# Attention layers on eight cores: banks of their own for the four score groups, and the engines' lists of work in another order

**Profile.** One profiled execution on the slowest core, in us unless ns is written; L12 is line 12 of the kernel. 1 busy time (PEld: TensorE's weight loads), 2 busy tenths in 40 slices (PEclk: granted clock), 3 DMA queues, 4 the chain that ended last, 5 costly groups with the idle time before them and its releaser, 6 DMA issues.

```text
span 991.7 us, 27749 instructions; the slowest of 8 cores (987.1 to 991.7 us)
## 1 busy us (share of the span) xinstructions
PE 833.0 (84%) x11244; PEld 691.5 (70%) x11244; DVE 603.9 (61%) x1365; ACT 664.5 (67%) x1866; POOL 465.6 (47%) x598
## 2 busy tenths in 40 slices
PE   3676667764799998899998999989999899989976
PEld 2554555552577877778877887778787778777866
DVE  2234443332577667866777667787768676767751
ACT  1344443331577787787789777887798779877771
POOL 0000001112776557755665566587556665666520
PEclk9999999996799999999999999999999999999997
DMA  8601100000000002230002500041202220121000
GB/s 261 188 3 47 61 29 3 4 3 3 1 2 2 1 1 71 64 129 2 2 1 87 176 2 1 1 128 45 91 2 86 94 84 2 44 84 52 6 7 6
DMA packets 11700, 46.44 MB, mean 47 GB/s; under 512 B 2096, under 2 KB 3888, under 8 KB 9648
## 3 DMA queue, kind: packets, MB, share of 16 engines
q1 hardware_dynamic: 11568, 44.61, 14.0%
HBM read 44.21 MB, written 0.39 MB: 45 GB/s over the span
## 4 chain that ended last, share of the span: by engine, by line
PE 36%; ACT 29%; DVE 4%; issue 4%; POOL 1%; DMA 1%; POOLq 0%; DVEq 0%; ACTq 0%
ACT pr L1061 14%; PE st L889 8%; PE mm L778 6%; PE st L865 4%; PE st L856 4%; PE tt L791 3%; ACT pT L993 3%; ACT L1061 2%; PE dd L841 2%; PE vv L889 2%; ACT xnT L993 2%; PE pt L824 2%; ACT sq L1021 2%; PE st L808 2%; PE dd L889 1%
## 5 line engine op out<-in xcount | busy, mean ns | idle before, releaser
L686 POOL TENSOR_TENSOR turned<-raw,rotl 128x256 f32<-128x256 f32 x184 | 135.9, 756 | 138.1 <-issue 89.2
L778 PE MATMUL mm<-wq_high,x_high 128*128 128x512 f32 x280 | 127.2, 454 | 4.1 <-POOL x_low L660 2.9
L1061 ACT ACTIVATE pr<-st,nb,qn 128x128 f32<-128x128 f32 x264 | 118.2, 498 | 1.6 <-DVE nb L1244 1.3
L242 POOL TENSOR_SCALAR xa<-hT 128x20 f32<-128x20 f32 x64 | 15.7, 276 | 212.5 <-DVE hT L371 212.5
L263 PE MATMUL gates<-wh,hT 128*32 128x192 f32 x1152 | 63.1, 337 | 61.5 <-DVE hT L371 61.5
L778 PE MATMUL mm<-wq_low,x_high 128*128 128x512 f32 x280 | 113.2, 404 | 0.0
L778 PE MATMUL mm<-wq_high,x_low 128*128 128x512 f32 x280 | 113.1, 404 | 0.0
L1199 DVE TENSOR_TENSOR qk<-raw,rotl 128x512 f32<-128x512 f32 x92 | 72.2, 784 | 24.1 <-ACT raw L993 24.1
L263 PEld LDWEIGHTS gates<-wh,hT 128*32 128x32 f32 x1152 | 31.1, 111 | 77.4 <-DVE hT L371 72.7
L313 ACT ACTIVATE state<-gates 128x192 f32<-128x192 f32 x72 | 23.8, 331 | 89.9 <-PE gates L263 89.9
L697 POOL TENSOR_TENSOR kn<-ss,power 128x8 f32<-128x8 f32 x48 | 81.3, 1694 | 4.0
(11 more groups left out here) (133 smaller groups left out, 2321.2 us busy)
## 6 DMA issues: line engine op xcount, KB each, us to landing
wq_stage<-in_Wqkv SPq DMA_DIRECT2D x36, 512.0 KB, 4.8
w<-in_W SPq DMA_DIRECT2D x6, 1408.0 KB, 7.0
wo<-in_Wo SPq DMA_DIRECT2D x6, 1024.0 KB, 7.0
w<-in_W SPq DMA_DIRECT2D x6, 768.0 KB, 5.4
xs<-in_steps_in SPq DMA_DIRECT2D x1, 1088.0 KB, 11.4
wx<-in_Wx SPq DMA_DIRECT2D x1, 1024.0 KB, 8.3
wh<-in_Wh SPq DMA_DIRECT2D x1, 1024.0 KB, 7.9
scales<-in_qk_scales SPq DMA_DIRECT2D x6, 128.0 KB, 14.3
```

The costliest lines, as they stand in the source:

```text
L686: ins = nc.gpsimd.tensor_tensor(dst[:, :, a, :], src[:, :, 1 - a, :], tab[:, :, a, :].broadcast_to([P, 8, HALF]), ALU.mult)
L778: ins = nc.tensor.matmul(mm[bank(y, c)][:, :], x_part[:, place, k, :], w_part[:, c, k, :], start=(k == 1 and n == 0), stop=(k == 0 and n = ...
L1061: ins = nc.scalar.activation(pr[:, q % 2, n * TILE:(n + 1) * TILE], columns(st_of[q], n), ACT.Exp, bias=nb[:, at:at + 1], scale=qn[:, x.b, ...
```

**Timings so far.**

| | before |
|---|---|
| median of 3 runs | 993.19 us (992.87 to 1062.62) |
| profiled execution, its time | 993.46 us |
| its span on the slowest core | 991.7 us (cores 987.1 to 991.7) |
| busy share of the span: PE, DVE, ACT, POOL | 84%, 61%, 67%, 47% |
| granted TensorE clock, by core | 0.974 to 0.978 |

**Task.**

```python
for i in range(DEPTH):          # 6
    x = attn_layer(shift_tokens(x), Wqkv[i], q_scale[i], k_scale[i], Wo[i]) + x
    x = ffn_layer(shift_tokens(x), ln_g[i], ln_b[i], W1[i], b1[i], W2[i], b2[i]) + x

def attn_layer(x, Wqkv, qs, ksc, Wo):
    q, k, v = jnp.split(x @ Wqkv, 3, -1)           # ... heads
    q, k = l2norm(q) * qs, l2norm(k) * ksc         # then rotary
    sim = jnp.einsum('bhwie,bhwje->bhwij', bq, bk2) * QK_SCALE   # own and previous window
    attn = jax.nn.softmax(jnp.where(mask, -jnp.finfo(sim.dtype).max, sim), -1)
    out = jnp.einsum('bhwij,bhwje->bhwie', attn, bv2)
    return out.reshape(b, n, INNER) @ Wo

def ffn_layer(x, g, bln, W1, b1, W2, b2):
    hg = layernorm(x, g, bln) @ W1 + b1
    a, gate = jnp.split(hg, 2, -1)
    return a * jax.nn.gelu(gate, approximate=False) @ W2 + b2
```

**Change tried.** The four score groups get banks of their own: st0, vv, st1 and dd. The seeds of groups 2 and 3 are written on VectorE at the end of the slot before, those of 0 and 1 on ScalarE. The values' two halves go to dd and pt. The probabilities and their transposes have four buffers each. In the FFN the first product's value columns 0 to 3 all go to dd (2 and 3 were in vv, with a product by zeros that closed that bank), and come ahead of gate columns 4 and 5. Scores of half 1 come ahead of the next tile's projections, and a part of the FFN's last product comes ahead of the scores of half 0. To make room in SBUF the final sum's buffer xo lies over a part of the scales and is loaded in the last layer.

```diff
-        pr = sb("pr", [P, 2, PIECE])
-        pT = sb("pT", [P, 2, PIECE])
+        pr = sb("pr", [P, 4, PIECE])
+        pT = sb("pT", [P, 4, PIECE])
...
-        st_of = [st[0], vv, st[1], st[0]]
+        st_of = [st[0], vv, st[1], dd]
+        values_in = [dd, pt]
...
-        U_ORDER = [2, 3, 4, 5, 0, 1]
+        U_ORDER = range(FCH)
...
 scores(x, h):
-                act_mask.wait(pe, x, 2 * h + 2)
+                (dve_mask if h else act_mask).wait(pe, x, 2)
...
 values(x, h):
                 if h == 0:
                     v_prev.wait(pe, x, 1)
-                else:
-                    act_dd.wait(pe, x, 1)
+                    act_st.wait(pe, x, 4)
...
 w1_val(x, j):
                 if j == 0:
-                    act_dd.wait(pe, x, 2)
-                bank, at = (st[1], j - 2) if j == 4 else (vv, j) if j >= 2 else (dd, j)
-                ins = w1_rows(bank, at, j, j in (0, 2), x.lo if j < 2 else 0)
-                if j == 3:
-
-                    ins = nc.tensor.matmul(columns(vv, 0, 2), zeros[:, 0:P], zeros[:, :], start=False, stop=True, skip_group_check=True)
+                    act_dd.wait(pe, x, 1)
+                bank, at = (st[1], 2) if j == 4 else (dd, j)
+                ins = w1_rows(bank, at, j, j == 0)
...
 TensorE's list:
             def slot(p, x, y, k):
+                w2_rows(p, 0)
+                qkv(k, 1, 1)
                 scores(x, 0)
                 turn_qk(x, 3)
-                w2_rows(p, 0)
+                qkv(k, 3, 1)
                 w2_rows(p, 1)
...
                 w2_rows(p, 2)
                 qkv(k, 5, 1)
-                qkv(k, 4, 1)
-                qkv(k, 4, 0)
                 qkv(k, 5, 0)
+                scores(x, 1)
                 qkv(y, 0, 1)
                 qkv(y, 0, 0)
                 qkv(y, 1, 1)
+                turn_p(x, 0)
                 qkv(y, 1, 0)
-                turn_p(x, 0)
-                scores(x, 1)
                 turn_p(x, 1)
+                qkv(y, 3, 1)
                 qkv(y, 2, 1)
                 qkv(y, 2, 0)
+                qkv(y, 3, 0)
+                turn_qk(k, 1)
+                turn_p(x, 2)
                 values(x, 0)
-                turn_qk(k, 1)
-                qkv(y, 3, 1)
-                qkv(y, 3, 0)
-                turn_p(x, 2)
                 turn_qk(k, 3)
                 turn_p(x, 3)
...
                 w1_gate(x, 3)
+                w1_val(x, 0)
+                w1_val(x, 1)
+                w1_val(x, 2)
+                w1_val(x, 3)
                 w1_gate(x, 4)
                 w1_gate(x, 5)
-                w1_val(x, 2)
-                w1_val(x, 3)
                 w1_val(x, 4)
                 qkv(y, 5, 0)
-                w1_val(x, 0)
-                w1_val(x, 1)
...
 ScalarE's gelu(x, j) and list:
                 elif j == 4:
-                    pe_val.wait(act, x, 3)
+                    pe_val.wait(act, x, 5)
...
                 gelu(x, 4)
+                gelu(x, 5)
                 mask_seed(y, 0)
                 mask_seed(y, 1)
-                gelu(x, 5)
                 take_v(y, 5)
                 split_w(y, slice(2, None))
-                mask_seed(y, 2)
...
 ScalarE's list after the exponentials:
+                square(y, 2)
                 take_turned(k, 1)
-                exp(x, 3, 2)
-                exp(x, 3, 3)
+                take_p(x, 2)
+                raw_copy(y, 2)
                 take_o(x, 0)
-                take_p(x, 2)
-                square(y, 2)
-                raw_copy(y, 2)
                 take_p(x, 3)
...
 VectorE's list:
-                mask_seed(x, 3)
...
+                mult(x, 0)
+                mult(x, 1)
                 mult(x, 2)
                 mult(x, 3)
-                fin_scale(y, 3)
                 mult(x, 4)
                 mult(x, 5)
+                mask_seed(y, 3)
                 split_w(y, slice(1, None))
-                mult(x, 0)
-                mult(x, 1)
+                mask_seed(y, 2)
```

More of the change, by code:

```diff
@@ L135 @@
     TILES.append(Tile(slot_number))
+assert all(t.feeds for t in TILES if t.asks)
 class Count:
@@ L434, in _, with layer_stage @@
                         dve.sem_inc(go, 1)
-def layer_stage(nc, sb0, sem0, xa, consts, weights, dram, out):
+def layer_stage(nc, sb0, sem0, xa, consts, weights, dram, own_x, out):
     with ExitStack() as ctx:
@@ L484, in layer_stage @@
         u = sb("u", [P, FCH, TILE])
-        zeros = sb("zeros", [P, 2 * TILE], mybir.dt.bfloat16)
+        zeros = sb("zeros", [P, TILE], mybir.dt.bfloat16)
         def pb(name):
@@ L492, in layer_stage @@
         st = [pb("st0"), pb("st1")]
-        cleared, bits_set, x0_in, edge_done, out_sum, stored = sem("cleared"), sem("bits_set"), sem("x0_in"), sem("edge_done"), sem("out_sum"), sem("stored")
+        cleared, bits_set, x0_in, edge_done, out_sum, stored, xo_in = sem("cleared"), sem("bits_set"), sem("x0_in"), sem("edge_done"), sem("out_sum"), sem("stored"), sem("xo_in")
         def pieces(tile):
@@ L518, in layer_stage @@
         pe_st, act_st = Count(sem("pe_st"), asked(4)), Count(sem("act_st"), asked(4))
-        act_mask = Count(sem("act_mask"), asked(4))
+        act_mask, dve_mask = Count(sem("act_mask"), asked(2)), Count(sem("dve_mask"), asked(2))
         pe_pt, act_pt = Count(sem("pe_pt"), fed(3, 4)), Count(sem("act_pt"), fed(1, 4))
@@ L558, in summed @@
         def summed(x):
-            return st[0] if x.feeds else pt
-        st_of = [st[0], vv, st[1], st[0]]
+            return st[0]
+        st_of = [st[0], vv, st[1], dd]
+        values_in = [dd, pt]
         def columns(bank, j, n=1):
@@ L637, in slot @@
                     sp.dma_start(w2_[:, :], W2[p.l + 1, :, :]).then_inc(w2_in, 16)
+                if x is not None and x.final and x.first_asks:
+                    rotl_in.wait(sp, x, 1, back=1)
+                    sp.dma_start(xo, own_x).then_inc(xo_in, 16)
                 if p is not None and p.final and p.feeds:
@@ L723, in slot @@
             def slot(p, x, y, k):
-                k_before(y)
                 table(k)
-                table(y)
                 turn(k, 1, 0)
@@ L729, in slot @@
                 turn(k, 3, 0)
+                k_before(y)
+                table(y)
                 turn(k, 3, 1)
                 norm(k, 1)
-                norm(k, 3)
                 turn(y, 0, 0)
                 turn(y, 0, 1)
+                norm(k, 3)
+                norm(y, 0)
                 turn(y, 1, 0)
                 turn(y, 1, 1)
-                norm(y, 0)
+                norm(y, 1)
                 turn(y, 2, 0)
-                norm(y, 1)
                 turn(y, 3, 0)
@@ L742, in slot @@
                 rstd(x)
+                norm(y, 2)
                 turn(y, 3, 1)
-                norm(y, 2)
                 norm(y, 3)
                 v_copy(y, 4)
-                v_copy(y, 5)
                 for tile in behind(y):
                     split_x(tile)
+                v_copy(y, 5)
             passes(slot)
@@ L758, in _ @@
             for scored in (*st, vv, dd):
-                ins = nc.tensor.matmul(scored[:, :].rearrange("p (g n) -> p g n", g=2), zeros[:, 0:P],
-                                       zeros[:, :].rearrange("p (o n) -> p o n", o=1).broadcast_to([P, 2, 2 * TILE]), start=True, stop=True)
+                ins = nc.tensor.matmul(scored[:, :].rearrange("p (g n) -> p g n", g=4), zeros[:, :],
+                                       zeros[:, :].rearrange("p (o n) -> p o n", o=1).broadcast_to([P, 4, TILE]), start=True, stop=True)
             ins.then_inc(bits_set, 1)
@@ L823, in turn_p @@
                 for n in range(HG):
-                    last_ins = nc.tensor.transpose(columns(pt, n), pr[:, q % 2, n * TILE:(n + 1) * TILE], ident[:, :])
+                    last_ins = nc.tensor.transpose(columns(pt, n), pr[:, q, n * TILE:(n + 1) * TILE], ident[:, :])
                 pe_pt.inc(last_ins)
@@ L840, in values @@
                             head, at = head_of(q, n), n * TILE + w * WINDOW
-                            last_ins = nc.tensor.matmul(dd[lo:lo + DHEAD, at:at + WINDOW], v[:, x.b, head * DHEAD:(head + 1) * DHEAD],
-                                                        pT[:, q % 2, at:at + WINDOW], start=True, stop=True, skip_group_check=True)
+                            last_ins = nc.tensor.matmul(values_in[h][lo:lo + DHEAD, at:at + WINDOW], v[:, x.b, head * DHEAD:(head + 1) * DHEAD],
+                                                        pT[:, q, at:at + WINDOW], start=True, stop=True, skip_group_check=True)
                 pe_dd.inc(last_ins)
@@ L852, in wo_first @@
                     act_st.wait(pe, x, 4)
-                    if not x.feeds:
-                        act_pt.wait(pe, x, 4)
                 for k in range(INNER // P // 2):
@@ L928, in slot @@
             def slot(p, x, y, k):
+                w2_rows(p, 0)
+                qkv(k, 1, 1)
                 scores(x, 0)
                 turn_qk(x, 3)
-                w2_rows(p, 0)
+                qkv(k, 3, 1)
```

(112 more changed lines are left out.)

**Effect.** The kernel now needs 3.1% more time.

| | before | after |
|---|---|---|
| median | 993.76 us | 1024.61 us |
| ratio, 95% interval | | 1.0307 (1.0293 to 1.0321) |
| span on the slowest core | 991.7 us | 1022.7 us |
| granted TensorE clock of that core (core 5 in both) | 0.975 | 0.978 |
| busy in the layers after 330 us: PE, DVE, ACT, POOL | 606, 464, 520, 389 us of 661 | 618, 493, 515, 380 us of 692 |

One of the four runs of each kernel (1062.62 and 1089.99 us) had one die in a slower state and is left out of the ratio.

What follows compares the result with a forecast made beforehand. TensorE and ScalarE were taken to set a slot of about 31 us in turns. A later start of the scores less what is given back left +0.7 us times 20 slots, +14 us; stated 1005 us, range 972 to 1032.

Steps and rivals of the forecast that it cites:

- delay of the scores: At the FFN's end: scores of half 0, and so the exponentials, start 1.0 to 1.3 us later in a slot.
- given back: In each slot: the dropped closing product and part of TensorE's 31 us of waits return about 0.4 us.
- 20 slots: Over the layers: the remaining loss of 0.7 us a slot was multiplied by 20, giving +14 us.
- early scores of half 1: Mid-slot: their maxima are ready long before ScalarE asks, but ScalarE was never idle for them; no size given.
- The strongest way to the other side: Freer order removes most TensorE waits and some layer-start idle time, late seeds hidden behind the moved product: near 970 us.
- the three waits it counted on: TensorE's waits before turning probabilities (20.0 us), for their scaling (5.4 us) and for the FFN's products (6.0 us).
- The wait of TensorE behind the seeds: Before the scores: seeds end about 2.0 us after value column 4, while TensorE has only 1.7 us of other work.
- a few us either way: At the layers' starts, with their loads of weights: time should change by a few us, up or down.

Runs made afterwards that it cites:

- the late FFN's end alone: Kernel before with only the changed order of value columns, gelu 4, two seeds and the last product's first part, no new banks or buffers: 1022.37 us, ratio 1.0291.

**Why the prediction was right in its direction and missed the size.**

The prediction was 1005 us (+12) with a range of 972 to 1032; the time was 1024.61 us (+31). "Slower by over 2%", which came, had a chance of 0.36, less than the 0.46 for a change within 2%. Its sum took a delay of the scores of 1.0 to 1.3 us a slot, less 0.4 us given back, so +0.7 us, times 20 slots. That makes +14 and 1007 us, 2 us over the 1005 that it states.

**The main cause.** A slot of this kernel is a closed loop: the FFN of one tile, the mask seeds and scores of the next, then its sixteen exponentials, its values and its FFN. Whatever delays the start of the scores is paid once in every inner slot. The change moved value columns 0 and 1 ahead of the three columns that gelu 4 waits for, put the mask seeds on ScalarE behind gelu 4 and 5, and put a part of the last product ahead of the scores. So the scores began 8.58 us after the turning of xn instead of 7.27 us, and the inner slot grew from 31.20 to 33.03 us. With only these moves made in the kernel before, and no new bank or buffer, it took 1022.37 us against 993.66 us. With the seeds alone put ahead of gelu 4 in the changed kernel it took 1016.23 us, and with the last product behind the scores as well 1009.16 us. In an inner slot the two gave 0.58 and 0.88 us of the scores' start back, so the larger share was the product, which waits for nothing there; the prediction named it without a size of its own.

**The step that ScalarE would gain nothing from early scores of half 1: right.** They now start about 5 us before VectorE comes to their maxima, because those stand behind the scaling of group 1 in VectorE's list, and ScalarE works without a gap up to the last exponential as before. In the kernel after, the scores of group 2 on TensorE, and then their maximum on VectorE:

```profile
642.52 0.33 PE L815 MATMUL st<-kT,qT 64*64 64x128 f32 x2
```

```profile
646.64 0.69 DVE L1259 TENSOR_TENSOR pr<-pr,rden 128x512 f32<-128x512 f32 x1
647.25 0.68 DVE L1237 TENSOR_REDUCE mx<-st 128x4 f32<-128x512 f32 x1
```

From the start of the scores to the last exponential's end it is 13.72 us before and 13.74 us after. The strongest way to the other side, that a freer order takes most of TensorE's waits away and ends near 970 us, did not come about either: the three waits it counted on went from 31.4 to 24.4 us in all, and 17.4 us of new ones came.

**The delay of the scores, put at 1.0 to 1.3 us: right in kind, a little too small.** It was 1.31 us with the closing product gone. With only these moves made in the kernel before, which keeps that product, it was 1.41 us. The wait of TensorE behind the seeds was put at 2.0 - 1.7 = 0.3 us and was 0.50 us.

**The step that failed is what was to be given back, 0.4 us a slot.** Only the closing product came back, 0.1 us by the two delays above. Of TensorE's waits, which were to give the rest, nothing did. The waits of TensorE for the turned probabilities fell only from 20.0 to 16.2 us and those for their scaling rose from 5.4 to 8.2 us. Besides, a TensorE that waits less in the middle of the slot does not shorten it: there ScalarE sets the pace. With the middle of the slot in its old order in the changed kernel, these two waits came to 24.7 and 13.9 us, more than in either kernel, and yet an inner slot was 0.55 us shorter.

**And a term was missing: 0.5 us behind the last exponential.** The values of half 0 now stand behind the turning of group 2's probabilities in TensorE's list, and behind a wait for the last exponential, since the fourth score group lives in dd, where they are summed. Before, they started 18.1 us into the slot, while the third group's exponentials ran; now at 22.4 us, behind all of them. In the kernel after (the turning, these values, the first product with Wo):

```profile
652.07 0.66 PE L831 MATMUL pt<-ident,pr 128*128 128x128 f32 x4
652.95 0.34 PE L847 MATMUL dd<-pT,va 128*64 128x64 f32 x4 [0.22 <-issue]
654.85 1.16 PE L860 MATMUL st<-oT,wo 128*128 128x128 f32 x8 [0.16 <-ACT oT L994]
```

In the list as it stands the bank keeps the values back by 0.22 us only; the rest is their place in the list. By the diff the bank would have held them in their old place too, as dd is free only with the last exponential; no run has them there. TensorE has that product to do, and ScalarE its copy to oT, in the stretch where the product with Wo waits for both: it starts 2.0 instead of 1.6 us behind the last exponential, and the values of half 1 follow after 3.11 instead of 2.59 us. With the values of half 0 put in the bank of the first group, and the order of the middle and of ScalarE's copies as before, the changed kernel took 1016.97 us, and the values of half 1 followed 2.58 us behind the last exponential again. That run changed bank and order together, so it does not share the 0.5 us out between them. The loss of an inner slot then is 1.3 + 0.5 us, times 16, 29 us, where the prediction had 0.7 us, times 20.

**Twenty slots was a poor multiplier.** There are 16 inner slots. The five layer starts grew by 1.5 us in all, so the prediction's "a few us either way" for them held. They do not always take a delay up, though: the late FFN's end alone, in the kernel before, cost them 5.0 us. What makes the difference was not tested.

**A rival that the prediction did not name, contention between VectorE and GpSimd, was real and off the path.** The scaling of k on VectorE (a product whose scale is broadcast) fell beside GpSimd's work much more often. It stands here before and after (durations: least, median, most, in ns; then first and last start):

```profile
L1224 DVE TENSOR_TENSOR qk<-qk,kn x48: 678/691/1551, 256.9 to 949.2; 128x512 f32<-128x512 f32 x48
```

```profile
L1225 DVE TENSOR_TENSOR qk<-qk,kn x48: 683/1217/1653, 255.6 to 979.1; 128x512 f32<-128x512 f32 x48
```

With the seeds and the last product put back, and half 0's values in the first group's bank with the old middle of the slot, the kernel took 996.60 us against 994.54 us, and the same operation was as slow there:

```profile
L1225 DVE TENSOR_TENSOR qk<-qk,kn x48: 683/1214/1661, 252.6 to 943.6; 128x512 f32<-128x512 f32 x48
```

With one of VectorE's two seeds back on ScalarE the changed kernel stayed at an inner slot of 33.00 us. The Trainium skill, "SBUF — State Buffer", section "SBUF: two separate sides", describes an exclusive lock: a VectorE operation with two SBUF inputs and a GpSimd operation that reads SBUF hold the shared port pair for the whole instruction, in turn. The trace agrees for GpSimd's elementwise products and copies: after the change 44 of the 48 scalings took over 0.9 us, and all 44 had such an operation beside them; before, one of 48 did. It does not agree for GpSimd's power operation, beside which VectorE's products kept their 0.68 us (lines in the last section). These operations have slack, so the slot did not grow with them.

**What to carry to other kernels.**

When engines work through fixed lists, look for the loop that one tile's work closes with the next one's, and ask of each moved operation whether it comes ahead of the loop's next step. An operation that waits for nothing still costs its full length there, while waits that are removed in a stretch set by another engine gave nothing back here.

A bank of its own for one buffer is a shared bank for what lived there before: follow each new wait in the diff to the time at which it can be met, and each moved operation to what the next step on the path now needs from it.

**What was not expected of the hardware.**

VectorE's product of 128 x 512 with a broadcast operand took 1.2 us instead of 0.69 us in the median once GpSimd's work fell beside it, and this cost nothing. It mattered which work. In the kernel after, beside GpSimd's power operation (128x8), and beside one of its elementwise products (128x256):

```profile
419.08 1.93 POOL L704 TENSOR_TENSOR qn<-ss,power 128x8 f32<-128x8 f32 x1
419.41 0.68 DVE L1225 TENSOR_TENSOR qk<-qk,kn 128x512 f32<-128x512 f32 x1
```

```profile
656.70 0.98 POOL L693 TENSOR_TENSOR turned<-raw,rotl 128x256 f32<-128x256 f32 x1
657.01 1.22 DVE L1225 TENSOR_TENSOR qk<-qk,kn 128x512 f32<-128x512 f32 x1
```

GpSimd's floor on the sums of squares (its lower bound), in turn, fell from 547 to 242 ns in the mean. Before, it took 0.57 us at 613.38 us, beside a product of VectorE, and 0.23 us at 616.08 us, with VectorE idle:

```profile
L695 POOL TENSOR_SCALAR ss<-ss 128x8 f32<-128x8 f32 x80 | 43.7, 547 | 32.6 <-DVE ss L1204 29.8
```

```profile
L702 POOL TENSOR_SCALAR ss<-ss 128x8 f32<-128x8 f32 x80 | 19.3, 242 | 28.5 <-DVE ss L1205 25.1
```

These are the groups by line after 330 us, before and after: busy us, mean ns of one, idle time before and what ended it.
